# A fused fusion block on eight cores: banks of the transposed maxima, places of idle products, and the order of calls on five engines

## The diff under test

The transposed maxima of n = 0, 1, 2 go to banks 4, 2, 2 in place of 7, 7, 2, and the waits that kept the old banks apart go or move. The lists of calls of all engines are put in another order. Idle products are placed anew (a `warm_keys` of four now stands among the queries), 75 in place of 82. ScalarE loads its function table ahead of use (`load_set`) at three places in place of five. New switches (squares before ropes, another order of ropes, sums of squares on GpSimd) are there and stay off, so `roped(n, k)` equals `nth(n, k)`.

```diff
@@ -83,7 +87,7 @@
 
         B_KV, B_HT, B_KT, B_Q = 0, (1, 6, 7), 1, ((2, 3), (4, 5), (6, 7))
         T_PAIR, S_PAIR, E_PAIR = 0, 1, 2
-        B_MT, B_C, B_X, B_WO = (7, 7, 2), (6, 7), (0, 1), (2, 3)
+        B_MT, B_C, B_X, B_WO = (4, 2, 2), (6, 7), (0, 1), (2, 3)
         B_HID, B_OUT = ((4, 5), (6, 7)), (0, 1)
 
         pix = sb("pix", [IMG, PIXEL_N])
...
+            engine = SUMMED_BY[n]
+            return q[f"ssq_{engine}"], 2 * SUMMED_BY[:n].count(engine) + k + 1
+
+        def roped(n, k):
+
+            return 2 * n + ROPE_ORDER[n].index(k) + 1
+
+        def squares_operands(n, k):
+            return ssq[:, ORDER[n], 8 * k:8 * k + 8], sq[:, k, :].rearrange("q (h d) -> q h d", h=8)
 
         def scaled(n, k):
             engine = SCALED_BY[n][k]
...
@@ -310,8 +327,8 @@
                 gp.wait_ge(c["e_act"], E_FROM[ORDER.index(2)] + i + 1)
                 gp.memset(p21[0:63, i, :, :, D - 1:D], 0.0).then_inc(c["fix_pool"], 1)
 
-            masks_rounded(), one_hots(), sums_of_inputs(), rotate(0, 0), rotate(0, 1), rotate(1, 0), values(), scale(1, 0)
-            rotate(1, 1), diagonal_low(), rotate(2, 0), scale(2, 0), rotate(2, 1), diagonal_high(), repaired(0), far_rounded()
+            masks_rounded(), one_hots(), sums_of_inputs(), rotate(0, 0), rotate(0, 1), rotate(1, 0), rotate(1, 1), rotate(2, 0)
+            scale(1, 0), diagonal_high(), values(), far_rounded(), diagonal_low(), rotate(2, 1), scale(2, 0), repaired(0)
             repaired(1)
 
         @block.vector
...
@@ -614,15 +635,15 @@
                 o = bank[B_OUT[g]][:, 0:(p.stop - p.start) * D].rearrange("q (t d) -> q t d", d=D)
                 ve.scalar_tensor_tensor(o_sb[:, p, :], o, 0.0, hC[:, p, :], ALU.max, ALU.add).then_inc(d["out_dve"], 1)
 
-            ones(), side_ones(), grids(), first_moments(0), tokens(), first_moments(1), first_normed(0), first_normed(1)
-            split_weights(0), split_weights(1), attended(), second_normed(), split_weights(2), own_routes(), ranks(), processed()
-            residual_low(0), moments(), query_rope(0, 0), residual_low(1), residual_low(2), query_rope(0, 1), query_rope(1, 0)
-            deviation(), key_rope(), query_rope(1, 1), norm_weights(), keys_rotated(), inverse_roots(0), key_squares()
-            query_rope(2, 0), keys_scaled(), scale(0, 0), values(), scale(0, 1), inverse_roots(1), keys_low(), query_rope(2, 1)
-            query_squares(2, 0), low(0, 0), scale(1, 1), row_max(0, 0), query_squares(2, 1), row_max(0, 1), inverse_roots(2)
-            low(0, 1), row_max(1, 0), value_ones(), low(1, 0), row_max(1, 1), low(1, 1), scale(2, 1), row_max(1, 2), row_max(1, 3)
-            reciprocals(0, 0), normalised(0, 0), low(2, 0), row_max(2, 0), reciprocals(0, 1), normalised(0, 1), row_max(2, 1)
-            low(2, 1), reciprocals(0, 2), normalised(0, 2), reciprocals(1, 0), normalised(1, 0), reciprocals(1, 1)
+            side_ones(), ones(), first_moments(0), grids(), tokens(), first_moments(1), first_normed(0), first_normed(1)
+            split_weights(0), value_ones(), split_weights(1), attended(), norm_weights(), second_normed(), split_weights(2)
+            own_routes(), ranks(), processed(), residual_low(0), moments(), residual_low(1), query_rope(0, 0), residual_low(2)
+            query_rope(0, 1), key_rope(), deviation(), keys_rotated(), query_rope(1, 0), key_squares(), query_rope(1, 1)
+            inverse_roots(0), keys_scaled(), scale(0, 0), values(), scale(0, 1), keys_low(), query_rope(2, 0), query_rope(2, 1)
+            inverse_roots(1), low(0, 0), row_max(0, 0), low(0, 1), row_max(0, 1), scale(1, 1), row_max(1, 0), query_squares(2, 0)
+            row_max(1, 1), query_squares(2, 1), row_max(1, 2), inverse_roots(2), low(1, 0), row_max(1, 3), low(1, 1), scale(2, 1)
+            low(2, 0), reciprocals(0, 0), normalised(0, 0), row_max(2, 0), reciprocals(0, 1), normalised(0, 1), low(2, 1)
+            reciprocals(0, 2), row_max(2, 1), normalised(0, 2), reciprocals(1, 0), normalised(1, 0), reciprocals(1, 1)
...
@@ -773,16 +798,15 @@
                 dst, src = hidden_operands(g, 0)
                 ac.activation(dst, src, ACT.Relu).then_inc(d["hid_act"], 1)
 
-            load_set(ACT.Sqrt, 0), rows(), deviation(0, slice(2, 3), 1), deviation(0, slice(0, 2), 2), padded(), first_inputs()
-            load_set(ACT.Exp, 1), first_exponentials(0), first_exponentials(1), load_set(ACT.Sqrt, 0), deviation(1)
-            second_inputs(), gelu(0), gelu(1), residual_high(0), load_set(ACT.Sqrt, 2), residual_high(1), residual_high(2)
-            deviation(2), squares(0, 0), squares(0, 1), key_squares(), query_roots(0), squares(1, 0), key_roots(), squares(1, 1)
-            keys_high(), query_roots(1), squares(2, 0), high(0, 0), high(0, 1), squares(2, 1), values(), query_roots(2)
-            high(1, 0), maxima(0), load_set(ACT.Exp, 1), high(1, 1), probabilities(0, 0), probabilities(0, 1), maxima(1)
-            high(2, 0), high(2, 1), probabilities(1, 0), probabilities(1, 1), maxima(2), probabilities(1, 2), contexts(0, 0)
-            contexts(0, 1), probabilities(2, 0), contexts(1, 0), probabilities(2, 1), contexts(1, 1), deviation(3, part(0), 1)
-            contexts(2, 0), inputs_copied(0), contexts(2, 1), picks_copied(0), deviation(3, part(1), 2), inputs_copied(1)
-            hidden(0), picks_copied(1), hidden(1)
+            rows(), deviation(0, slice(2, 3), 1), deviation(0, slice(0, 2), 2), padded(), first_inputs(), load_set(ACT.Exp, 1)
+            first_exponentials(0), first_exponentials(1), load_set(ACT.Sqrt, 2), deviation(1), second_inputs(), gelu(0), gelu(1)
+            residual_high(0), residual_high(1), residual_high(2), deviation(2), squares(0, 0), key_squares(), squares(0, 1)
+            key_roots(), query_roots(0), squares(1, 0), keys_high(), squares(1, 1), high(0, 0), high(0, 1), query_roots(1)
+            high(1, 0), squares(2, 0), values(), maxima(0), high(1, 1), squares(2, 1), query_roots(2), load_set(ACT.Exp, 1)
+            probabilities(0, 0), maxima(1), probabilities(0, 1), high(2, 0), high(2, 1), probabilities(1, 0), probabilities(1, 1)
+            probabilities(1, 2), maxima(2), contexts(0, 0), contexts(0, 1), probabilities(2, 0), probabilities(2, 1)
+            contexts(1, 0), contexts(1, 1), deviation(3, part(0), 1), inputs_copied(0), contexts(2, 0), contexts(2, 1)
+            deviation(3, part(1), 2), picks_copied(0), inputs_copied(1), hidden(0), picks_copied(1), hidden(1)
 
         @block.tensor
         def _(pe):
...
@@ -1023,6 +1047,9 @@
                     pe.wait_ge(b["khi_act"], 1)
                 else:
                     pe.wait_ge(c["s_dve"], S_FROM[n] + u)
+                    if n == 2 and u == 0:
+
+                        pe.wait_ge(c["mt_act"], 2)
                 pe.wait_ge(q["hi_act"], nth(n, u // 2 if t == 2 else 1))
                 if t < 2:
                     f, qs, at, w = (1 - u if n == 0 else u), range(4), 0, P if (u == 0) == (n == 0) else BLOCK
@@ -1045,10 +1072,8 @@
                 pe.wait_ge(c["s_dve"], S_FROM[n + 1])
                 if n == 0:
 
-                    pe.wait_ge(q["rope_dve"], nth(2, 1))
-                    pe.wait_ge(q["sq_act"], nth(2, 1))
-                elif n == 1:
-                    pe.wait_ge(c["mt_act"], n)
+                    pe.wait_ge(q["rope_dve"], roped(1, 0))
+                    pe.wait_ge(q["sq_act"], nth(1, 0))
                 transposed(bank[B_MT[n]][0:16, 384:512],
                            negm[:, ORDER[n], :, :, :].rearrange("q g f p -> q (g f p)")).then_inc(c["mt_pe"], 1)
 
@@ -1096,8 +1121,6 @@
                     pe.wait_ge(up["set_vone"], 1)
                     pe.wait_ge(b["v_pool"], 1)
                     pe.wait_ge(b["v_act"], 1)
-                if v == 1:
-                    pe.wait_ge(c["mt_act"], 2)
                 if v > 1:
                     pe.wait_ge(*divided(v - 2))
                 if t == 2 and m == 0:
...
@@ -1203,24 +1226,25 @@
                 if 3 in chunks:
                     ins.then_inc(d["out_pe"], 1)
 
-            warm_pixels(10), rows(), warm_tokens(3), columns(), warm_tokens(3), tokens(), warm_tokens(3), warm_tokens(3)
-            centred(0), first_transposed(0), first_transposed(1), centred(1), warm_first(3), first_scores(0), first_scores(1)
-            warm_first(4), first_contexts(), warm_first(9), centred(2), second_transposed(), warm_route(7), routes()
-            first_hidden(0), warm_route(8), first_hidden(1), first_bias(), first_outputs(0), first_outputs(1), warm_hidden(1)
-            residual_transposed(0), warm_hidden(7), residual_transposed(1), queries(0, 0), queries(0, 1), residual_transposed(2)
-            queries(1, 0), queries(1, 1), keys_values(0), queries(2, 0), keys_values(1), keys_values(2), keys_transposed()
-            queries(2, 1), queries_transposed(0, 0), queries_transposed(0, 1), warm_scores(7), scores(0, 0)
```

(70 more changed lines are left out.)

## The program it belongs to

```python
h = _L0_tok_ref(x, L0_tok_W, L0_tok_b)
h = jnp.concatenate([h, txt], axis=1)
h = h + _L0_attn_ref(_layernorm(h, axis=-1))
h = h + _L0_ffn_ref(_layernorm(h, axis=-1), ...)
h = h + _L1_attn_ref(_layernorm(h, axis=-1), L1_attn_wq, L1_attn_wkv, L1_attn_wo, ...)
h = h + _L1_ffn_ref(_layernorm(h, axis=-1), ...)
...
# _L1_attn_ref
q = _rmsnorm(_rope(q), q_norm_w)
k = _rmsnorm(_rope(k), k_norm_w)
mask = (cols <= rows) & (rows - cols <= WINDOW)
scores = jnp.einsum('bqgtd,bqgsd->bqgts', q, k) * scale
scores = jnp.where(mask[None, None, None], scores, NEG)
attn = jax.nn.softmax(scores, axis=-1)
out = jnp.einsum('bqgts,bqgsd->bqgtd', attn, v)
return out @ wo.T
```

## Baseline

| what | before |
| --- | --- |
| time, median of 3 runs (lowest to highest) | 95.56 us (92.25 to 97.17) |
| the profiled execution | 92.2 us |
| its slowest core (6), span | 90.4 us |
| the other seven cores, spans | 86.3 to 87.1 us |
| busy on core 6: PE / DVE / ACT / POOL | 74.5 / 53.2 / 41.8 / 19.7 us |
| idle products (128x256) | 82, mean 327 ns |

### Profiler output for the unedited kernel

The page is one execution under the profiler, slowest core; times in us unless marked ns, Lnnn a source line. Parts: engine busy times, 40 slices in busy tenths (PEclk is TensorE's granted clock), DMA queues, the critical chain, the costliest instruction groups (busy, mean ns, idle before and its releaser), DMA issues.

```text
span 90.4 us, 2209 instructions; the slowest of 8 cores (86.3 to 90.4 us)
## 1 busy us (share of the span) xinstructions
PE 74.5 (82%) x863; PEld 55.8 (62%) x863; DVE 53.2 (59%) x169; ACT 41.8 (46%) x134; POOL 19.7 (22%) x33
## 2 busy tenths in 40 slices
PE   3999999979987630299868899879899997889990
PEld 2754377738664520277745668746789887576980
DVE  5037530584969999989989844683006309462630
ACT  6013268112739799868048245143760291415210
POOL 4000293011000591089949000020000000000000
PEclk9999999999999995559999999999999999999999
DMA  1989930000000000000000000000000000000001
GB/s 37 143 215 313 308 119 0 7 0 0 4 0 7 4 0 0 0 0 0 0 0 4 0 0 10 1 0 2 2 7 0 7 0 7 0 0 4 0 7 44
DMA packets 1578, 2.83 MB, mean 31 GB/s; under 512 B 592, under 2 KB 1248, under 8 KB 1568
## 3 DMA queue, kind: packets, MB, share of 16 engines
q1 hardware_dynamic: 1568, 2.69, 11.2%
HBM read 2.57 MB, written 0.10 MB: 29 GB/s over the span
## 4 chain that ended last, share of the span: by engine, by line
PE 53%; DVE 28%; ACT 8%; issue 5%; DMA 2%; SPq 1%; DVEq 0%; ACTq 0%
PE pair L790 48%; ACT p L744 6%; PE pair L802 5%; DVE qa L516 4%; DVE negm L548 4%; DVE qb L516 2%; DVE qL L538 2%; DMA hot<-mT 2%; DVE on L561 2%; ACT oT L633 1%; DVE sums L343 1%; DVE qa L532 1%; DVE xhl L453 1%; DVE h L397 1%; DVE ssq L522 1%
## 5 line engine op out<-in xcount | busy, mean ns | idle before, releaser
L790 PE MATMUL pair<-idle 128*128 128x256 bf16 x82 | 14.8, 327 | 1.5 <-DVE idle L319 1.5
L790 PEld LDWEIGHTS pair<-idle 128*128 128x128 bf16 x82 | 8.8, 115 | 4.3 <-DVE idle L319 1.5
L744 ACT ACTIVATE p<-pair 128x1024 f32<-128x1024 f32 (+1 forms) x7 | 6.3, 902 | 9.8 <-PE pair L790 9.8
L273 POOL TENSOR_TENSOR qa<-qa,qb 128x512 f32<-128x512 f32 x6 | 7.6, 1274 | 9.8 <-DVE qb L516 9.8
L790 PE MATMUL pair<-vz,p 128*64 128x65 f32 x128 | 8.3, 223 | 0.7 <-DVE on L561 0.5
L548 DVE TENSOR_REDUCE negm<-pair 128x4 f32<-128x768 f32 (+2 forms) x8 | 7.6, 955 | 1.9 <-PE pair L790 1.9
L790 PE MATMUL pair<-vx,p 128*64 128x65 f32 x128 | 8.4, 224 | 0.0
L790 PEld LDWEIGHTS pair<-vz,p 128*64 128x64 f32 x128 | 7.3, 138 | 1.5 <-issue 0.9
L790 PEld LDWEIGHTS pair<-vx,p 128*64 128x64 f32 x128 | 7.3, 138 | 0.4 <-issue 0.4
L554 DVE RECIPROCAL rec<-pair 128x5 f32<-128x5 f32 (+1 forms) x9 | 1.7, 188 | 9.2 <-PE pair L790 9.2
L723 ACT ACTIVATE sq<-pair 128x64 f32<-128x64 f32 x32 | 6.6, 238 | 0.5 <-DVE qb L516 0.4
(11 more groups left out here) (167 smaller groups left out, 164.7 us busy)
## 6 DMA issues: line engine op xcount, KB each, us to landing
wts<-weights SPq DMA_DIRECT2D x1, 960.0 KB, 8.9
rts<-route SPq DMA_DIRECT2D x1, 481.0 KB, 6.0
w_raw<-wqkv SPq DMA_DIRECT2D x1, 320.0 KB, 5.3
mk_raw<-masks SPq DMA_DIRECT2D x1, 224.0 KB, 6.8
rps<-ropes SPq DMA_DIRECT2D x1, 208.0 KB, 5.9
fst<-first SPq DMA_DIRECT2D x1, 132.0 KB, 2.4
h<-txt SPq DMA_DIRECT2D x1, 96.0 KB, 3.3
hot<-mT SPq DMA_DIRECT2D x6, 4.0 KB
```

The lines of the kernel that those rows point to most:

```text
L273: gp.tensor_tensor(x, x, y[:, :, ::-1], ALU.add).then_inc(q["rot_pool"], 1)
L744: ac.activation(dst, src, ACT.Exp).then_inc(c["e_act"], 1)
L790: return pe.matmul(dst, lhsT, rhs, start=start, stop=stop, skip_group_check=True)
```

## On the chip

The kernel now needs 4.8% more time.

| | before | changed |
| --- | --- | --- |
| median of 10 runs (lowest to highest) | 95.4 us (92.22 to 97.17) | 96.7 us (96.41 to 98.69) |
| ratio, 95% interval | | 1.0477 (1.0409 to 1.0545) |
| the profiled execution, slowest span | 92.2 us, 90.4 us | 95.28 us, 93.5 us |
| spans of the other seven cores | 86.3 to 87.1 us | 90.7 to 93.3 us |

The kernel is 4.8% slower, where 2% and more of gain was forecast. The telling row is the last one: in the profiled executions one core in eight was late before, and all eight are in the changed kernel. In other executions one to seven cores of eight spanned 89 us or more before (14 executions, run beside the experiments), and six to eight in the changed kernel (11 executions).

What follows compares the result with a forecast made beforehand. VectorE's road to the keys, then the exponent ladder on one late core, was taken to bound the kernel; 92.2 - 2.4 + 0.5 - 0.6 gave about 89.7 us, set at 90.4 as the measured median lies higher, range 87.8 to 93.8 us.

Steps and rivals of the forecast that it cites:

- The end is set by one late core, and there by two stretches.: Whole kernel: the slowest core ends it, paced by VectorE until the keys, then from about 50 us by exponents and maxima.
- VectorE's road to the keys: Stretch up to the scaled keys, finished at 37.78 us; VectorE busy 3.93 of 4.00 us from 34 to 38 us.
- the ladder of exponents: From about 50 us on: exponents, exponentials and transposed maxima pace the kernel, TensorE filling nearly every gap.
- the sum: Forecast for an execution like the profiled one: 92.2 - 2.4 + 0.5 - 0.6, or about 89.7 us.
- The keys some 1.5 us sooner and the first score maxima some 2 us sooner.: VectorE before the attention scores: key work goes ahead of one pair of query ropes, about 1.2 us.
- These exponents start 2.4 us sooner: Second tile's exponents: maxima get their own bank and an earlier copy, start near 54.7 us instead of 57.13.
- Seven idle products between the residual transposes, 0.93 us.: TensorE between the residual transposes: idle products go, where seven took 0.93 us.
- The other side as forecast: Twelve idle products (about 1.6 us) and two context blocks (about 1.1 us) delay real work: 94.9 us; slower by over 2%: 0.10.

## Review

### Why the prediction was wrong

**The main cause.** The changed kernel is slower since TensorE stays at the lower level of its clock (1.2 GHz) for its first 22 to 23 us on all eight cores of the profiled execution, where before one of eight stayed there until about 17.5 us. The list drops ScalarE's table load at the very start; it then runs (1.28 us) between the first product and its copy, and TensorE idles for 1.23 us there. With six idle products put in that gap, and nothing else changed, the kernel took 90.4 us, a ratio of 0.964 to before, in place of 96.7 us and 1.048 (each ratio to the kernel before on its own chip). The load itself stayed as late as it was. That 90.4 us is also the number that was forecast is luck: it comes from no core being late (86.9 to 87.8 us, where seven on-time cores before spanned 86.3 to 87.1), not from the attention. The kernel before with its first load taken out and the same gap filled took 92.3 us, and 89.9 us in its fastest execution.

**"The end is set by one late core, and there by two stretches."** This is the step that failed. The late core was seen, not why it was late. The two stretches that were named, VectorE's road to the keys and the ladder of exponents, both behind 34 us, were the same on the cores that were on time: from the first residual rows (the input of the windowed attention) to the finished keys 11.53 us, and to the second tile's exponents 30.88 and 30.89 us, on the late core and on core 3. The late one had lost 4.15 us by those rows (26.25 against 22.10 us), with the first pair of 64x512 weight products in 2.07 instead of 1.12 us. A forecast of the slowest of eight cores had to ask what the change does to the stage that makes one of them slow.

**Dropping the first table load: no term of the sum had it.** Taken out of the kernel before by itself it gave 95.4 us (ratio 1.020), with all eight cores late in the profiled execution (91.2 to 92.6 us); with the gap filled by six idle products as well, 92.3 us. It isn't all: with the load back in the changed kernel the time was still 96.4 us (ratio 1.040). TensorE's list up to the first residual transpose (its front list) has fewer idle products, and a core that misses the early rise stays low longer: three cores still took 5.05 us for the router's 28 products, where the others took 2.71 us, and two of them spanned 94.4 and 94.7 us. With the load back and the front list of before too, the kernel took 93.05 us (1.006). Which of the moved idle products matter wasn't isolated; four put back ahead of the first contexts changed nothing beyond the noise (1.037).

The Trainium skill, page "ScalarE: Activation LUTs", section "What ACT_TABLE_LOAD costs", has about 1283 ns for the load, and this trace agrees with 1.28 us; the drain of about 1380 ns that it adds for a switch isn't seen here. The copy starts at 5.91 us, right behind the load that began at 4.62 us, and behind the next load (6.15 us) the square root starts at 7.44 us.

**"The keys some 1.5 us sooner and the first score maxima some 2 us sooner."** Wrong. In the changed kernel with the load put back and the front list of before, counted from the first residual rows, the keys were finished after 11.85 us (before 11.53) and the first maxima began after 17.25 us (before 17.13), core 3 in both. The rope of one pair did move behind the keys, but the two key steps now run beside GpSimd's additions and take 1.02 and 1.78 us instead of 0.35 and 0.88: 1.57 us longer, which is all that was to be won. No run kept the order and moved the additions away, so the cause of the stretch rests on the times of the instructions. The sum moved VectorE's steps with their old durations; one that stretches beside GpSimd can't be moved so. The Trainium skill, page "SBUF — State Buffer", section "SBUF: two separate sides", says that a VectorE instruction with two SBUF inputs and a GpSimd one that reads SBUF exclude each other for a whole instruction. The trace agrees: the 0.35 us key step began at 28.49 us, GpSimd's addition ended at 29.29, and the step at 29.51 us; of the second step's three instructions one took 1.26 us beside the next addition (1.26 us) and the other two 0.34 us each.

**"These exponents start 2.4 us sooner" by the bank of their own and the earlier copy.** Mis-sized. From the transpose of the second tile's maxima to the exponents it took 3.19 us on the slowest core before (53.94 to 57.13) and 3.19 us after (57.15 to 60.34): the copy had waited hardly at all behind the exponential, and copy, queue and transfer are the same (from the issue of the move to the exponents 2.59 and 2.58 us). What is gained is that the transpose no longer stands behind other products once the maxima are there: with the load put back and the front list of before, 0.6 us from the residual rows to these exponents (30.31 against 30.89 us, core 3), 0.7 us to the last output.

**"Seven idle products between the residual transposes, 0.93 us."** They are gone, and the second residual row is split 1.2 us sooner after the first residual rows (2.36 against 3.56 us), but VectorE is busy with the first queries either way; nothing of it reached the keys.

**The other side as forecast: idle products and contexts ahead of real work, 94.9 us.** The time came out beyond it, by another way. The twelve idle products cost where the clock is low: 2.70 us on core 4, whose granted clock was 0.66 between 50 and 55 us, against 1.48 us at full speed; the fall of the clock there cost this core 1.6 us. It isn't bound to the new order: with the load taken out of the kernel before and the gap filled, one core's granted clock read 0.50 and 0.52 between 45 and 55 us, and it spanned 90.6 us where the other seven spanned 87.1 to 88.0. Why some cores fall there and others don't stays open, and no run took out the twelve products or the two blocks of contexts by themselves.

### What to carry to other kernels

Where TensorE hasn't reached its upper level yet, look at the first microseconds first: a gap of 1.23 us there decided some 6 us of 97, and idle products in it were worth more than every reordering behind it. A helper that "only" loads a table ahead of use is part of TensorE's chain if what it delays is the copy that TensorE waits for. With eight cores the slowest counts: compare the slowest core with the others, product by product, before costing a change, and don't move a VectorE step with two SBUF operands beside a GpSimd one at its old duration.

### What the runs showed of the hardware

- With the same instructions and hardly different arrival times, some cores of a chip come to full speed within 8 us and others not before 17 to 30 us. Before it was one of eight in the profiled execution. In the changed kernel with its gap filled it was none of eight, and no core spanned more than 88.7 us in any of five executions. What decides it from core to core was not found.
- The granted clock of a stretch reads 1.00 ahead of the record's first event even where products take 2.07 instead of 1.12 us. Durations of equal products are the safer reading of the early stage.
- A late first copy costs less than its lateness: with the gap filled the copy is still a table load late (5.91 instead of 4.35 us), but the first residual rows come at 22.94 to 23.28 us on all eight cores, against 21.69 to 22.69 us on the seven on-time cores before and 26.25 us on the late one.
